# Attention on one core: the product of the output with the reciprocal denominators on GpSimd, last in its slot, in place of VectorE

## The chip, the cores and the metric

The kernel runs on one core of a Trainium2 chip. The metric is the device time of one execution in microseconds (us). The profiler names the engines PE (TensorE, with PEld for its weight loads), DVE (VectorE), ACT (ScalarE), POOL (GpSimd) and SP (SyncE, which here only issues DMAs).

## The reference, cut to what matters

The reference runs two layers on an input of shape 2 x 96 x 256 x 256. The first layer normalizes, cuts the image into overlapping windows of 16 x 16 pixels with a step of 14, applies attention in each window, adds the windows back and averages where they overlap, and then runs a convolutional MLP. The second layer clusters patches. The change touches the attention of the first layer alone:

```python
q = (y @ wq).reshape(b * n, ps * ps, HEADS, hd_q).transpose(0, 2, 1, 3)
...
scores = jnp.einsum('bhnd,bhmd->bhnm', q, k) / jnp.sqrt(jnp.float32(hd_q))
attn = jax.nn.softmax(scores, axis=-1)
out = jnp.einsum('bhnm,bhmd->bhnd', attn, v)
out = out.transpose(0, 2, 1, 3).reshape(b * n, ps * ps, c)
tok = out @ wproj + tok
```

There are 19 x 19 = 361 window positions, 4 heads, 256 tokens in a window, 24 value channels to a head. The softmax is divided out late: the kernel forms the unnormalized output and the denominators together, and multiplies by the reciprocals of the denominators before the projection with `wproj`.

## The kernel before

The kernel is a row of stages, one after the other. The change lies in `stage_attend`. One pair is one window position with the windows of both images (512 tokens in all), and every engine runs its own loop over the 361 pairs, written as a software pipeline by `pipeline`: in step t an engine works on pairs t+2 to t-2. The order in which an engine does its work is the order in which its code is written, and semaphores alone tie the engines together. `after(engine, semaphore, per, t, k)` waits until the semaphore has reached t * per + k.

For pair t, TensorE makes q and k (L529, from the staged window `xw`), the scores for the maxima (L481, eight units), the scores again in the transposed form with the maxima subtracted (L491, four units), the unnormalized output with the denominators in `psO` (L503), and the projection `p_mm` (L564, which reads `rcp`). VectorE takes the maxima (L656), turns them into `nmx`, which TensorE transposes (L518, the first instruction of a step), and makes the rest `rest` that is left of q and k after their first bfloat16 part (L674). ScalarE copies `psO` to `os` (L596). VectorE then spreads each head's denominator over that head's rows (a shuffle, L681, from `os` to `rcp`). ScalarE makes reciprocals of it in two passes over `rcp`, a logarithm (L601) and an exponential (L603), counted by `d_rcp`. VectorE multiplies `os` by `rcp` into `rcp` (L687, counted by `o_n`), and TensorE projects it (L564, counted by `p_mm`).

GpSimd runs in slots, 19 to a strip of windows and 19 strips. In the slot of pair p it does `split(p - 1)` (L742, L744: the second and third bfloat16 part of q and k, for which SP then issues 12 transfers into `qs` and `ks`, L462 and L465), `stage(p)` (L732: copies the window into `xw`, which L529 of that pair reads), and `gather` for pair p - 5 (L762, L763 or L765: adds the projected window into the strip `av`). Some slots have more work behind them: in seven slots of a strip GpSimd issues a load of the next strip (L717) ahead of the slot and a store of the last one (L722) behind it, and one load more stands behind these; `finish` halves the overlaps of the strip before in three parts (part 0, L770, behind slot 1; part 1, L770, L789 and L798, behind slot 4; part 2, L809, behind slot 5). In the first strip there are the loads alone.

In TensorE's step t, L529 is for pair t + 2 and L564 for pair t - 2. So GpSimd's slot of pair p = t + 2 holds what L529 of step t needs.

Of the kernel before, what the change touches and what calls it, by code (L numbers as in the profile page):

```python
# [20 lines left out]
ALU = mybir.AluOpType  # L21
# [65 lines left out]
def after(eng, s, per, t, k=0):  # L87

    v = t * per + k
    if not isinstance(v, int) or v > 0:  # L90
        eng.wait_ge(s, v)
# [280 lines left out]
def stage_attend(nc, e):  # L372
# [11 lines left out]
    NP = NSTRIP * NSTRIP  # L384
# [7 lines left out]
    with ExitStack() as ctx:  # L392
# [4 lines left out]
        def sem(name):  # L397
            return nc.alloc_semaphore(f"at_{name}")
# [20 lines left out]
        os_ = sb("os", [P, T2])  # L419
        rcp = sb("rcp", [P, T2])  # L420
# [13 lines left out]
        t_mm, t_exp, pv_mm, o_sb, spread, d_ln, d_rcp, o_n, p_mm, p_sb, acc, fin = (  # L434
            sem(n) for n in ("t_mm", "t_exp", "pv_mm", "o_sb", "spread", "d_ln", "d_rcp", "o_n", "p_mm", "p_sb", "acc", "fin"))
# [184 lines left out]
        def _(dve):  # L620
# [38 lines left out]
            def step(t, m, has):  # L659
# [22 lines left out]
                if has(t):  # L682
                    reduce(t, 4)
                    reduce(t, 5)
                if has(t - 2):
                    after(dve, d_rcp, 1, t - 2, 1)
                    nc.vector.tensor_tensor(rcp[:], os_[:], rcp[:], ALU.mult).then_inc(o_n, 1)  # L687
                if has(t):
                    reduce(t, 6)
                    reduce(t, 7)  # L690
# [9 lines left out]
        def _(pool):  # L700
            FIN = 5
            LAG = 5
# [3 lines left out]
            def fixed(v):  # L706
                return isinstance(v, int)
# [29 lines left out]
            def split(p):  # L737

                part = one(parts, p % 2)
                after(pool, qk_rest, 1, p, 1)  # L740
                after(pool, qk_lo, 1, p)
                nc.gpsimd.tensor_copy(part[:, 1, :], rest[:]).then_inc(qk_mid, 1)  # L742
                after(pool, qk_mid, 1, p, 1)
                nc.gpsimd.tensor_tensor(part[:, 2, :], rest[:], part[:, 1, :], ALU.subtract).then_inc(qk_lo, 1)  # L744

            def gather(i, j):

                p = i * NW + j
                opening, closing = fixed(j) and j == 0, fixed(j) and j == NW - 1
                after(pool, p_sb, 1, p, 1)  # L750
                after(pool, acc, 2, p)
                if opening and not (fixed(i) and i < 2):
                    after(pool, a_out, 16 * STORES, i, -16 * STORES)
                    after(pool, fin, FIN, i, -1)
                seen = 0 if opening else PS - 2 if closing else PS - STEP
                col = LAST if closing else j * STEP
                strip_ = one(av, i % 2)
                o3 = pw[:].rearrange("c (r w) -> c r w", w=PS)
                pool.nop().then_inc(e.passed, 1)
                if seen:  # L760
                    both = strip_[:, :, bass.ds(col, seen)]
                    nc.gpsimd.tensor_tensor(both, both, o3[:, :, 0:seen], ALU.add).then_inc(acc, 1)  # L762
                    nc.gpsimd.tensor_copy(strip_[:, :, bass.ds(col + seen, PS - seen)], o3[:, :, seen:]).then_inc(acc, 1)  # L763
                else:
                    nc.gpsimd.tensor_copy(strip_[:, :, 0:PS], o3).then_inc(acc, 2)  # L765
# [46 lines left out]
            def slot(i, j):  # L812

                p = i * NW + j
                if not fixed(p) or 1 <= p <= NP:
                    split(p - 1)
                if not fixed(p) or p < NP:
                    stage(i, j)
                if not fixed(p) or p >= LAG:
                    if fixed(j) and j < LAG:  # L820
                        gather(i - 1, NW - LAG + j)
                    else:
                        gather(i, j - LAG)

            def strip(i):

# [1014 lines left out]
```

## Time and profile before

| what | us |
|---|---|
| median of 3 runs (9518.53 to 9526.84) | 9520.23 |
| profiled execution, its own time | 9547.47 |
| its span | 9545.9 |
| first and last transpose L518 in the profile's attention | 788.0 and 4277.3 |
| mean length of one product L687 on VectorE | 0.69 |

The span is the time from the first to the last instruction of one profiled execution. Rows of the trace give a start in us from the beginning of the span, a duration, the engine, the line and the tiles, and in brackets how long the engine had been idle before and what ended that.

### The profile page before, as it was taken

To read this page: it belongs to the slowest core of one execution; us is meant where nothing else is said; L and a number is where in the kernel's file an instruction comes from. 1 tells how busy PE (TensorE), PEld (TensorE's weight loads), DVE (VectorE), ACT (ScalarE), POOL (GpSimd) and SP (SyncE) were. 2 spreads that over 40 slices of the span, in tenths; PEclk is the share of its full clock that TensorE was granted. 3 is DMA by queue.
4 is the path that set the end of the run, shared out by engine and by line. 5 is a ranking of instruction groups with operands and counts; after the bars stand their busy time and mean duration, and the time that the engine had idled before them with its cause. 6 is when DMAs were issued, how large, how long until landed. Compare 5 with 4: busy or idle time off the path is not lost. (4 is left out here: it accounts for less than half of the span.)

```text
span 9545.9 us, 166288 instructions
## 1 busy us (share of the span) xinstructions
PE 8184.8 (86%) x46897; PEld 4117.1 (43%) x46897; DVE 6041.2 (63%) x11948; ACT 5463.1 (57%) x8674; POOL 2031.3 (21%) x2821
## 2 busy tenths in 40 slices
PE   2979999999999999996888799976666999979998
PEld 0325555555555555542222255532222555545554
DVE  6347777777777777773444366643334777757776
ACT  2976777777777777776999822221112444434444
POOL 0003444444444444431000022223331000000000
PEclk9989999999999999998999999987777999989999
DMA  7663333343333334325777699999995211112220
GB/s 268 198 181 95 120 116 106 110 122 109 105 118 119 106 108 124 110 73 155 200 200 200 176 297 307 309 273 271 266 274 157 53 30 49 40 40 53 53 53 27
DMA packets 1102803, 1376.83 MB, mean 144 GB/s; under 512 B 120978, under 2 KB 892114, under 8 KB 1083922
## 3 DMA queue, kind: packets, MB, share of 16 engines
q1 hardware_dynamic: 835536, 1149.79, 41.8%
q0 software_dynamic: 30672, 110.12, 4.4%
q10 hardware_dynamic: 236530, 116.22, 4.1%
q8 instruction: 21, 0.34, 0.0%
q14 instruction: 44, 0.36, 0.0%
HBM read 655.91 MB, written 432.93 MB: 114 GB/s over the span
## 5 line engine op out<-in xcount | busy, mean ns | idle before, releaser
L656 DVE TENSOR_REDUCE at_mx<-at_psS 128x2 f32<-128x512 f32 x2888 | 1890.8, 685 | 110.0 <-PE at_psS L481 38.6
L579 ACT ACTIVATE at_pr<-at_psT 128x1024 f32<-128x1024 f32 x1444 | 1438.9, 1024 | 470.8 <-PE at_psT L491 470.7
L481 PE MATMUL at_psS<-at_ks,at_qs 96*128 96x256 bf16 x5776 | 1001.6, 275 | 46.9 <-DVE at_mx L656 3.2
L491 PE MATMUL at_psT<-at_qs,at_ks 98*128 98x256 bf16 x5776 | 874.7, 273 | 44.3 <-DMA at_qs<-at_nmt 43.6
L1261 PE MATMUL ct_ps<-ct_zin,ct_w 96*96 96x512 f32 x1024 | 624.5, 778 | 321.6 <-DVE ct_out L1300 285.4
L1137 PE MATMUL cv_ps<-cv_hin,cv_band 128*128 128x390 f32 x2304 | 777.5, 496 | 82.5 <-POOL cv_band L1125 73.0
L503 PE MATMUL at_psO<-at_pr,at_vs 128*32 128x256 f32 x11552 | 773.6, 385 | 2.1 <-ACT at_pr L579 2.1
L1175 DVE TENSOR_TENSOR cv_z<-cv_d,cv_hin 64x1152 f32<-64x1152 f32 x384 | 545.4, 1420 | 303.6 <-ACT cv_d L1154 297.7
L481 PEld LDWEIGHTS at_psS<-at_ks,at_qs 96*128 96x128 bf16 x5776 | 481.8, 98 | 550.8 <-DVE at_mx L656 428.0
L491 PEld LDWEIGHTS at_psT<-at_qs,at_ks 98*128 98x128 bf16 x5776 | 529.2, 97 | 266.9 <-issue 205.5
L1571 ACT ACTIVATE cl_fsq<-cl_ps_p 128x512 f32<-128x512 f32 x512 | 305.7, 597 | 544.5 <-PE cl_ps_p L1448 544.5
L1137 PEld LDWEIGHTS cv_ps<-cv_hin,cv_band 128*128 128x128 f32 x2304 | 429.4, 190 | 430.8 <-POOL cv_band L1125 65.0
L1274 ACT ACTIVATE ct_res<-ct_xin,ct_shift,ct_gain 96x1024 f32<-96x1024 f32 x128 | 151.7, 1232 | 783.8 <-DMA ct_ain<-attended 783.8
L1448 PE MATMUL cl_ps_p<-cl_g,cl_wft 97*128 97x512 f32 x1024 | 553.8, 624 | 44.6 <-ACT cl_g L1565 44.6
L1154 ACT ACTIVATE cv_d<-cv_ps,cv_bias 128x1170 f32<-128x1170 f32 x192 | 237.3, 1236 | 600.2 <-PE cv_ps L1137 582.3
L1125 POOL COPY cv_band<-cv_bandr 128x256 f32<-128x256 f32 x192 | 199.5, 1039 | 1789.5 <-DMA cv_bandr<-taps_padded 1766.7
L1448 PE MATMUL cl_ps_p<-cl_g,cl_wvt 97*128 97x512 f32 x1024 | 577.5, 648 | 0.3
L969 PE MATMUL ex_ph<-ex_yt,ex_w1n 96*96 96x512 f32 x1024 | 489.3, 600 | 85.1 <-ACT ex_hid L1004 85.0
L1300 DVE TENSOR_TENSOR ct_out<-ct_ps,ct_res 96x512 f32<-96x512 f32 x256 | 159.7, 680 | 611.7 <-DMA x<-ct_out 562.6
L564 PE MATMUL at_psM<-at_rcp,at_wp 128*96 128x512 f32 x722 | 398.9, 634 | 166.8 <-DVE at_rcp L687 166.8
L1261 PEld LDWEIGHTS ct_ps<-ct_zin,ct_w 96*96 96x96 f32 x1024 | 213.6, 216 | 732.2 <-issue 429.3
L503 PEld LDWEIGHTS at_psO<-at_pr,at_vs 128*32 128x32 f32 x11552 | 301.5, 109 | 486.8 <-ACT at_pr L579 284.3
(205 smaller groups left out, 14615.3 us busy)
## 6 DMA issues: line engine op xcount, KB each, us to landing
at_qs<-at_parts SPq DMA_DIRECT2D x2166, 64.0 KB, 2.5
at_ks<-at_parts SPq DMA_DIRECT2D x2166, 64.0 KB, 2.5
hidden<-ex_hid SPq DMA_DIRECT2D x144, 792.0 KB, 7.3
cv_hin<-hidden SPq DMA_DIRECT2D x192, 594.0 KB, 5.4
hidden_sum<-cv_z ACTq DMA_DIRECT2D x192, 576.0 KB, 6.0
ct_zin<-hidden_sum SPq DMA_DIRECT2D x126, 768.0 KB, 17.5
at_ys<-y_normed POOLq DMA_DIRECT2D x152, 384.0 KB, 5.3
stats_xin<-x SPq DMA_DIRECT2D x24, 2048.0 KB, 7.2
```

The source lines that it names most:

```text
L481: mm = nc.tensor.matmul(psS[:, u % 2, (h % 2) * TOK:(h % 2 + 1) * TOK], qs[0:KQ, m, h, b * TOK + nt * P:b * TOK + nt * P + P], ks[0:KQ, m, ...
L491: mm = nc.tensor.matmul(psT[:, u % 2, h % 2, kt * TOK:(kt + 1) * TOK], ks[0:KM, m, h, b * TOK + kt * P:b * TOK + kt * P + P], qs[0:KM, m, ...
L503: mm = nc.tensor.matmul(psO[h * VW:(h + 1) * VW, b * TOK:(b + 1) * TOK], vs[:, m, b * 2 + kt, h * VW:(h + 1) * VW], pr[:, 2 * b + h // 2, ...
L564: nc.tensor.matmul(psM[0:C, :], wp[:], rcp[:], start=True, stop=True).then_inc(p_mm, 1)
L579: nc.scalar.activation(pr[:, u].rearrange("p h k n -> p h (k n)"), psT[:, u % 2, :, :], ACT.Exp).then_inc(t_exp, 1)
L656: nc.vector.tensor_reduce(mx[:, 2 * hp:2 * hp + 2, b * 2 + nt], psS[:, u % 2, :].rearrange("p (h k) -> p h k", h=2), AX.X, ALU.max).then_i ...
L969: nc.tensor.matmul(ph[:, k % 2, :], w1n[:, k % 2 * C:(k % 2 + 1) * C], yt[:, o, s * T:(s + 1) * T], start=True, stop=True).then_inc(h_mm, 1)
L1137: mm = nc.tensor.matmul(ps[:, m % 2, j, 0:JN * NO].rearrange("p (k b o) -> p (k b) o", k=JN, b=B), band[:, m, sh].rearrange("p s r -> p (s ...
L1175: nc.vector.tensor_tensor(z[rows, m].rearrange("p k b w -> p (k b) w"), d[rows, m % 2].rearrange("p j (q o) -> p (j q) o", o=WB + 1)[:, :, ...
L1261: mm = nc.tensor.matmul(ps[:, s, :], w2[:, k, :], zin[:, m, k, :, s, :], start=(k == 0), stop=(k == G - 1))
L1448: nc.tensor.matmul(ps_p[:, u % 2, :], w[:, f * P:(f + 1) * P], g[:, m, h * T:(h + 1) * T], start=True, stop=True).then_inc(S["p_mm"], 1)
L1571: nc.scalar.activation(fsq[:, m, f, h * T:(h + 1) * T], ps_p[:, u % 2, :], ACT.Square).then_inc(S["f_sq"], 1)
```

## The change

The product of `os` and `rcp` leaves VectorE's step and becomes a function `divide` on GpSimd. It is called last in a slot, behind `gather`: in the slot of pair p for pair p - 4, so that in the slot of p = t + 2 it makes the product of pair t - 2. It waits for the same semaphore, `d_rcp`, and counts the same one, `o_n`. Nothing else changes.

```diff
@@ -682,9 +682,6 @@
                 if has(t):
                     reduce(t, 4)
                     reduce(t, 5)
-                if has(t - 2):
-                    after(dve, d_rcp, 1, t - 2, 1)
-                    nc.vector.tensor_tensor(rcp[:], os_[:], rcp[:], ALU.mult).then_inc(o_n, 1)
                 if has(t):
                     reduce(t, 6)
                     reduce(t, 7)
@@ -742,6 +739,11 @@
+            def divide(p):
+
+                after(pool, d_rcp, 1, p, 1)
+                nc.gpsimd.tensor_tensor(rcp[:], os_[:], rcp[:], ALU.mult).then_inc(o_n, 1)
@@ -821,6 +823,8 @@
                         gather(i - 1, NW - LAG + j)
                     else:
                         gather(i, j - LAG)
+                if not fixed(p) or LAG - 1 <= p < NP + LAG - 1:
+                    divide(p - (LAG - 1))
```

On VectorE, in the loop's step, the shuffle, the four maxima behind it and the product stood like this before (line numbers of the kernel before):

```order
L681 STREAM_SHUFFLE at_rcp<-at_os 128x512
L91 REGISTER_ALU
L656 TENSOR_REDUCE at_mx<-at_psS 128x2
L91 REGISTER_ALU
L656 TENSOR_REDUCE at_mx<-at_psS 128x2
L687 TENSOR_TENSOR at_rcp<-at_os,at_rcp 128x512
L91 REGISTER_ALU
L656 TENSOR_REDUCE at_mx<-at_psS 128x2
L91 REGISTER_ALU
L656 TENSOR_REDUCE at_mx<-at_psS 128x2
L693 TENSOR_SCALAR at_nmx<-at_mx 128x16
```

And they stand like this in the changed kernel, whose lines behind the product have numbers lower by three:

```order
L681 STREAM_SHUFFLE at_rcp<-at_os 128x512
L91 REGISTER_ALU
L656 TENSOR_REDUCE at_mx<-at_psS 128x2
L91 REGISTER_ALU
L656 TENSOR_REDUCE at_mx<-at_psS 128x2
L91 REGISTER_ALU
L656 TENSOR_REDUCE at_mx<-at_psS 128x2
L91 REGISTER_ALU
L656 TENSOR_REDUCE at_mx<-at_psS 128x2
L690 TENSOR_SCALAR at_nmx<-at_mx 128x16
```

The product is gone from between the maxima, and the last two maxima follow the first two directly.

On GpSimd, in the loop of the seven slots with a load and a store, the end of a slot's `gather` and what follows stood like this before (the next slot's `split`, L742, follows the load):

```order
L762 TENSOR_TENSOR at_av<-at_av,at_pw 96x32x2
L763 ISA
L763 COPY at_av<-at_pw 96x32x14
L91 REGISTER_ALU
L722 ISA
L722 DMA attended<-at_av 96x2x512
L843 REGISTER_ALU
L843 COMPARE_AND_BRANCH
```

In the changed kernel (L764 and L765 are `gather`, L746 is the product, L719 the store):

```order
L764 TENSOR_TENSOR at_av<-at_av,at_pw 96x32x2
L765 ISA
L765 COPY at_av<-at_pw 96x32x14
L91 REGISTER_ALU
L746 TENSOR_TENSOR at_rcp<-at_os,at_rcp 128x512
L91 REGISTER_ALU
L719 ISA
L719 DMA attended<-at_av 96x2x512
L847 REGISTER_ALU
L847 COMPARE_AND_BRANCH
```

The product stands behind `gather` and ahead of the store, of the loop's next load and of the next slot's `split` and `stage`.

On GpSimd, behind slot 4 of a strip, where part 1 of `finish` follows, there stood before:

```order
L763 COPY at_av<-at_pw 96x32x2
L91 REGISTER_ALU x2
L770 TENSOR_TENSOR at_av<-at_av,at_half 96x32x3x2
L789 TENSOR_TENSOR at_av<-at_av,at_half 96x32x14
L91 REGISTER_ALU
L798 ISA
L798 TENSOR_TENSOR at_av<-at_av 96x512
```

And in the changed kernel (L772, L791 and L800 are `finish`):

```order
L765 COPY at_av<-at_pw 96x32x2
L746 TENSOR_TENSOR at_rcp<-at_os,at_rcp 128x512
L91 REGISTER_ALU x2
L772 TENSOR_TENSOR at_av<-at_av,at_half 96x32x3x2
L791 TENSOR_TENSOR at_av<-at_av,at_half 96x32x14
L91 REGISTER_ALU
L800 ISA
L800 TENSOR_TENSOR at_av<-at_av 96x512
```

The part of `finish` comes behind the product, and the next slot's `split` behind both.

## Rows read from the trace of the kernel before

**Rows 1.** Page, each engine's busy us (share of the span) and instructions.

```profile
PE 8184.8 (86%) x46897; PEld 4117.1 (43%) x46897; DVE 6041.2 (63%) x11948; ACT 5463.1 (57%) x8674; POOL 2031.3 (21%) x2821
```

**Rows 2.** Page's costliest groups (busy, mean ns | idle before), then the waits.

```profile
L491 PE MATMUL at_psT<-at_qs,at_ks 98*128 98x256 bf16 x5776 | 874.7, 273 | 44.3 <-DMA at_qs<-at_nmt 43.6
...
L564 PE MATMUL at_psM<-at_rcp,at_wp 128*96 128x512 f32 x722 | 398.9, 634 | 166.8 <-DVE at_rcp L687 166.8
...
DVE at_nmt L665 <- PE at_psM L518: 473.0, 361, 2.0
```

**Rows 3.** Timeline of one step: start us, duration us, engine, line.

```profile
3016.33 0.63 ACT L603 ACTIVATE at_rcp<-at_rcp 128x512 f32<-128x512 f32 x1
...
3017.00 0.69 DVE L687 TENSOR_TENSOR at_rcp<-at_os,at_rcp 128x512 f32<-128x512 f32 x1 [0.47 <-ACT at_rcp L603]
...
3017.74 1.10 PE L564 MATMUL at_psM<-at_rcp,at_wp 128*96 128x512 f32 x2 [0.37 <-DVE at_rcp L687]
...
3020.32 0.23 PE L518 MATMUL at_psM<-at_identb,at_nmx 128*32 128x128 bf16 x1
...
3020.94 1.10 PE L529 MATMUL at_psM<-at_xw,at_wqk 97*128 97x512 f32 x2
...
3025.93 0.64 ACT L603 ACTIVATE at_rcp<-at_rcp 128x512 f32<-128x512 f32 x1
```

**Rows 4.** Timeline of the same step: VectorE's rest, GpSimd's slot.

```profile
3013.30 0.68 DVE L674 TENSOR_TENSOR at_rest<-at_psM,at_parts 128x512 f32<-128x512 f32 x1
...
3014.30 0.60 POOL L742 CAST at_parts<-at_rest 128x512 f32 x1 [1.88 <-DVE at_rest L674]
...
3016.20 0.73 POOL L732 COPY at_xw<-at_ys  x2
...
3020.42 0.56 POOL L763 COPY at_av<-at_pw 96x448 f32 x1
```

**Rows 5.** GpSimd's groups by form; its first copies, the TensorE instruction after them.

```profile
L798 POOL TENSOR_TENSOR at_av<-at_av x30 | 37.5, 1269 | 4.3 <-POOL at_av L789 4.3
...
L809 POOL TENSOR_TENSOR at_av<-at_av,at_half 96x512 f32 x30 | 30.5, 1036 | 0.0
...
713.30 2.04 PE L529 MATMUL at_psM<-at_xw,at_wqk 97*128 97x512 f32 x2 [37.84 <-POOL at_xw L732]
...
712.41 0.74 POOL L732 COPY at_xw<-at_ys 97x256 f32<-97x256 f32 x2 [10.26 <-DMA at_ys<-y_normed]
```

**Rows 6.** Timeline of GpSimd behind slots; last, a group by form.

```profile
2617.59 0.24 POOL L763 COPY at_av<-at_pw 96x64 f32 x1
...
2622.22 0.61 POOL L742 CAST at_parts<-at_rest 128x512 f32 x1
...
2626.99 0.61 POOL L765 COPY at_av<-at_pw 96x512 f32 x1 [1.67 <-ACT at_pw L614]
2627.57 2.03 POOL L809 TENSOR_TENSOR at_av<-at_av,at_half 96x512 f32 x2
...
2646.81 0.56 POOL L763 COPY at_av<-at_pw 96x448 f32 x1
...
2648.85 0.64 POOL L717 DMA_DIRECT2D at_ys<-y_normed  x1 [0.59 <-issue]
...
L770 POOL TENSOR_TENSOR at_av<-at_av,at_half 96x896 f32 x15 | 25.2, 1681 | 5.1 <-POOL at_av L763 5.1
```

**Rows 7.** Timeline of SP's queue in the same step.

```profile
3016.42 3.73 SPq L462 DMA_DIRECT2D at_qs<-at_parts  x6
3020.20 4.02 SPq L465 DMA_DIRECT2D at_ks<-at_parts  x6
```

**Rows 8.** Timeline of TensorE; then windows: us, busy by engine, PEclk, DMA.

```profile
3946.95 0.61 PE L491 MATMUL at_psT<-at_qs,at_ks 98*128 98x256 bf16 x4 [1.55 <-DMA at_qs<-at_nmt]
...
3948.00:3951.50 3.50, 3.50 (x20) 2.55 (x19) 2.10 (x4) 3.47 (x6) 0.12 (x1) 0.60 0.24 82
...
3010.72:3020.32 9.60, 9.10 (x79) 5.16 (x78) 7.54 (x15) 7.14 (x10) 3.89 (x8) 1.00 0.46 121
```

## The prediction

> **What bounds the kernel now.** I read the page's list of costliest groups first, then the waits, then the order of time inside the attention stage. TensorE is busy for 86% of the span and VectorE for 63% [rows 1]. Inside the attention one repeat of the loop over pairs takes 9.60 us: ScalarE's second pass over `rcp` (its reciprocals) begins at 3016.33 and again at 3025.93 [rows 3]. TensorE works through nearly all of that. Its only regular idle time stands before the projection `p_mm` (L564): 0.37 us in the step shown, 166.8 us in all, all of it ended by VectorE's product L687 [rows 2]. So in this stage TensorE's own order sets the pace, and the product is the one wait in it. VectorE itself waits 473.0 us for the transposes of TensorE, 1.31 us in each of 361 steps [rows 2]: it has time to spare.
>
> The chain around the product closes on itself [rows 3]. Reciprocals are ready at 3016.33 + 0.63 = 3016.96; the product runs from 3017.00 to 3017.69; `p_mm` starts at 3017.74, which is 0.78 us after the reciprocals. From there TensorE has no gap to the transpose L518 of the next step at 3020.32 (2.58 us), and the next reciprocals are ready at 3025.93 + 0.64 = 3026.57 (6.25 us later). 0.78 + 2.58 + 6.25 = 9.61, the step.
>
> **What is removed.** VectorE loses 361 products of 0.69 us and the 0.47 us of waiting before each [rows 3], 1.16 us a step. Behind them stand the last two maxima and the two instructions that make `nmx`, which the next transpose needs. VectorE now waits for that transpose, not the transpose for VectorE, so I count this relief at nothing. Were its cover gone, it would be worth up to 1.16 us a step.
>
> **The product on GpSimd, first cost: the wait of `p_mm`.** GpSimd has not run this product. It starts when ScalarE's semaphore arrives: GpSimd's cast L742 started 0.32 us after VectorE's L674 ended (3013.98 to 3014.30) [rows 4]; I take 0.33. Its length lies between 1.04 us (96x512, one operand repeated) and 1.27 us (96x512, both operands read in full) [rows 5]; partitions work side by side and both operands here are full, so I take 1.27. From GpSimd to TensorE, the copies ended at 712.41 + 0.74 = 713.15 and L529 started at 713.30: 0.15 us [rows 5]; VectorE to TensorE above took 0.05, the other bound. Together 0.33 + 1.27 + 0.15 = 1.75 us where 0.78 stood: 0.97 us longer. Nothing covers this, because TensorE's own row is full up to the wait. L564 stands 722 times, two passes to a product [rows 2]: 361 x 0.97 = **350 us**. The lower bound, with 1.04 and 0.05, is 0.64 a step or 231 us.
>
> **Second cost: what is queued behind the waiting instruction.** The product is last in a slot, and GpSimd comes to it long before the reciprocals are there: in the step shown it would be done with `gather` at 3020.98 and wait for those of 3026.57 [rows 3, 4]. Behind it stand, in order: the slot's DMA issues or a part of `finish` where there is one, then `split` (L742, L744), then `stage` (L732). `stage` feeds L529 of TensorE's next step. Before, `split` ran at 3014.30, as soon as L674 was done, and `stage` ended at 3016.93, 4.01 us ahead of L529 at 3020.94 [rows 3, 4]. Now both come after the product.
>
> From reciprocals to reciprocals over this path: 0.33 + 1.27 + 2.63 (L742 start to L732 end) + 0.15 + 5.63 (L529 to the next reciprocals, 3020.94 to 3026.57) = 10.01 us. Over `p_mm` it is 0.33 + 1.27 + 0.15 + 8.83 = 10.58. So a plain slot hides `split` and `stage` with 0.57 us to spare, and everything over 0.57 us that stands between the product and `split` stops TensorE at L529. It does not come back later, since TensorE is the chain:
> - A store and a load issued: from the end of L763 (2646.81 + 0.56) to the end of L717 (2648.85 + 0.64) 2.12 us [rows 6]. Stall 1.55. Seven slots in each of 17 strips: 119 x 1.55 = 184 us.
> - A load alone: 0.59 + 0.64 = 1.23 us [rows 6]. Stall 0.66, 17 + 8 times: 17 us.
> - `finish` part 1: L763 ended at 2617.83, `split` began at 2622.22 [rows 6]: 4.39 us, stall 3.82. Part 2: 2627.60 to 2629.60, stall 1.43. Part 0: 1.68 and 0.34 before it, stall 1.45 [rows 6]. 18 x 6.70 = 121 us.
>
> Sum **322 us**. Without any gap before a store or load it would be 1.29 instead of 2.12, and 99 us less. The 12 transfers that SP issues after `split` move too: in the step shown they run from 3016.42 to 3024.22 [rows 7]. `split` (1.90 us, from L742's start to L732's [rows 4]) now ends 0.33 + 1.27 + 1.90 = 3.50 us after the reciprocals, at 3020.46, so they come 4.2 us later, to 3028.4. Their first user is two steps on, after a transpose at about 3031.9, and a stall at L529 moves that user as well. I cost this at nothing; it has about 3 us less what the last one takes to land.
>
> **A gain.** TensorE now waits 43.6 us in all before L491 for the transfer of `nmt` [rows 2]; I put that down to the stores and loads it shares the DMA engines with, so to the DMA slots. A stall of 1.55 us at L529, ahead of L491, gives that transfer the time: **-44 us**.
>
> **Sum.** 350 + 322 - 44 = 628 us on the profiled execution's own 9547.5 us (span 9545.9): 10175. The median of the three runs before is 9520.2, 27 less, so I forecast 10148, **10150 us**. The bounds above (231 for 350, 99 less) take the sum to 410, that is 9930; the likeliest case has 10030 to 10230 as its own range.
>
> **Rivals.**
>
> *The clock falls in the new waits.* TensorE's granted clock is 1.00 in a plain stretch, but just after a wait of 1.55 us before L491 at 3946.95 it was 0.60 on average over 3.5 us in which TensorE was busy throughout [rows 8], so 1.4 us of full-speed work was lost. The levels are 2.4 and 1.2 GHz. The wait of 0.37 us in the plain step did not do this. The new waits are 1.34 us before `p_mm` and 1.55 in the DMA slots, near the row that did. If a fall follows each wait of `p_mm`, 361 x 1.4 = 505 us are added, less what the stalls at L529 take up (119 + 36 + 18 slots at 1.4, 25 at 0.66: 259): 246. If every second does, 123. I give 10330 us, between these. For it speaks the row; against it that the wait lies below the one that fell. The Trainium skill, "TensorE: Matmul & The Clock Gate", section "HAM oscillation — how this bites in real kernels", says that a loop whose waits leave TensorE idle can throttle it anew in each round; by that rule this rival would be the forecast, and one row of the trace agrees with it.
>
> *Only the wait of `p_mm` grows.* If GpSimd's queue is hidden after all, because a stall lets the other engines catch up, 350 us are left: 9870 us. Against it: L529 follows `stage`, and the 5.63 us behind L529 hold no idle time to give back.
>
> *Not slower.* VectorE's 1.16 us would have to bring the reciprocals earlier; they begin with VectorE's shuffle. The point is 0.97 us: from there on the product on GpSimd costs nothing, and GpSimd, free earlier too, holds nothing up. At 1.16 the result is 0.19 x 361 = 69 us under before, 9451 us. For it: VectorE is 63% busy and has a wait in each step. Against it: that wait is 1.31 us for TensorE's transpose, so VectorE already follows TensorE and the shuffle's source is TensorE's product. The Trainium skill, "Perfetto Trace Analysis", section "Optimizing Scalar/DVE Operations", says that moving work even to GpSimd may make sense where VectorE is saturated; the rows show it is not, so the rule's condition is not met here.
>
> **Chances.** The forecast 0.55; the falling clock 0.25; only the wait of `p_mm` 0.12; not slower 0.03; a further bound not seen above, SP's transfers above all, 0.05 and longer. The range 9960 to 10430 leaves out the 9870 case, the not slower one and the far end of the last, 2 in 10. Under 0.2% (19 us) a measurement of this kernel tells nothing from no change; every case but one is far beyond it. Faster 0.02, same 0.01, slower 0.97.
>
> **What would show it.** Right: product about 1.27 us on GpSimd; TensorE's wait before L564 about 520 us in all, released by GpSimd; a new wait before L529 released by `at_xw` of about 320 us, in 11 of 19 slots of a strip; plain steps of about 10.6 us, 12.1 with store and load, 14.4 after `finish` part 1; no wait left for `nmt`. Wrong: a product far from 1.27 us, no wait at L529, waits before the maxima's products for `qs` and `ks`, or a granted clock well below 1.00 in the stage.

## The result and the profile after

The changed kernel takes 9928.33 us (median of 4 runs, 9901.16 to 9940.77), the kernel before on the same chip 9519.38 us (9504.06 to 9526.84). The ratio is 1.0428, with a 95% interval of 1.0403 to 1.0453: 409 us slower. The forecast was 10150 us, with a range down to 9960. The direction is right; the size is 222 us too large and the time lies 32 us below the range.

The profiled execution took 9901.16 us. First the page, with the same lines as in [rows 1] and [rows 2]:

```profile
PE 8243.4 (83%) x46897; PEld 4126.7 (42%) x46897; DVE 5944.3 (60%) x11587; ACT 5500.4 (56%) x8674; POOL 2452.5 (25%) x3182
...
L746 POOL TENSOR_TENSOR at_rcp<-at_os,at_rcp 128x512 f32<-128x512 f32 x361 | 456.3, 1264 | 1945.5 <-ACT at_rcp L603 1945.5
L491 PE MATMUL at_psT<-at_qs,at_ks 98*128 98x256 bf16 x5776 | 878.5, 274 | 1.1 <-ACT at_pr L579 0.7
...
L564 PE MATMUL at_psM<-at_rcp,at_wp 128*96 128x512 f32 x722 | 398.5, 634 | 366.5 <-POOL at_rcp L746 366.5
...
L529 PE MATMUL at_psM<-at_xw,at_wqk 97*128 97x512 f32 x722 | 412.6, 654 | 219.6 <-POOL at_xw L729 218.7
```

The product takes 1.264 us on GpSimd. TensorE's wait before `p_mm` (L564) is now ended by it and grew from 166.8 to 366.5 us. There is a second wait that was not there, before L529 (219.6 us, nearly all ended by `stage`, L729; 37.5 of them stand before the first L529 of the stage, as 37.8 did before the change). The wait of L491 for `nmt` is gone (43.6 before). All three are the places that the prediction named; the sizes differ.

Now the attention from its first transpose to its last, first of before and then of after (time, busy time of PE, PEld, DVE, ACT, POOL, granted clock, share of DMA, GB/s). The first transpose of before starts at 738.1; the 788.0 in the table ahead is a slip, and no number was worked out from it.

```profile
738.10:4277.30 3539.20, 3290.86 (x27683) 1855.81 (x27683) 2728.16 (x5395) 2567.16 (x3591) 1493.98 (x2515) 1.00 0.36 110
```

```profile
728.30:4672.30 3944.00, 3354.41 (x27682) 1868.17 (x27682) 2633.33 (x5036) 2607.61 (x3591) 1907.71 (x2874) 0.99 0.30 99
```

The stage grew by 404.8 us, close to the 409 between the medians. (Outside it the two profiled executions differ by some 50 us in the other direction, in code that the change does not touch; their own times differ by 354.) The granted clock was 0.99 over the stage, where it was 1.00.

The timeline of after shows a plain step, then the slot behind `finish` part 1, then a slot with a store and a load. L518 marks the beginning of each step.

```profile
3020.41 0.63 ACT L603 ACTIVATE at_rcp<-at_rcp 128x512 f32<-128x512 f32 x1
...
3021.12 1.26 POOL L746 TENSOR_TENSOR at_rcp<-at_os,at_rcp 128x512 f32<-128x512 f32 x1 [5.71 <-ACT at_rcp L603]
...
3022.44 1.10 PE L564 MATMUL at_psM<-at_rcp,at_wp 128*96 128x512 f32 x2 [0.98 <-POOL at_rcp L746]
...
3025.01 0.23 PE L518 MATMUL at_psM<-at_identb,at_nmx 128*32 128x128 bf16 x1
...
3035.23 0.23 PE L518 MATMUL at_psM<-at_identb,at_nmx 128*32 128x128 bf16 x1
...
3039.36 1.12 PE L529 MATMUL at_psM<-at_xw,at_wqk 97*128 97x512 f32 x2 [3.36 <-POOL at_xw L729]
...
3040.84 1.94 PE L503 MATMUL at_psO<-at_pr,at_vs 128*32 128x256 f32 x16
...
3050.55 0.23 PE L518 MATMUL at_psM<-at_identb,at_nmx 128*32 128x128 bf16 x1
...
3062.17 0.23 PE L518 MATMUL at_psM<-at_identb,at_nmx 128*32 128x128 bf16 x1
...
3068.65 1.27 POOL L746 TENSOR_TENSOR at_rcp<-at_os,at_rcp 128x512 f32<-128x512 f32 x1 [5.01 <-ACT at_rcp L603]
3069.86 0.68 POOL L719 DMA_DIRECT2D attended<-at_av  x1
...
3070.72 0.64 POOL L714 DMA_DIRECT2D at_ys<-y_normed  x1 [0.18 <-issue]
3071.36 0.62 POOL L739 CAST at_parts<-at_rest 128x512 f32 x1
...
3072.55 0.23 PE L518 MATMUL at_psM<-at_identb,at_nmx 128*32 128x128 bf16 x1
...
3074.06 1.12 PE L529 MATMUL at_psM<-at_xw,at_wqk 97*128 97x512 f32 x2 [0.74 <-POOL at_xw L729]
...
3083.68 0.23 PE L518 MATMUL at_psM<-at_identb,at_nmx 128*32 128x128 bf16 x1
```

What the reader is to see:

- **Plain step.** From 3025.01 to 3035.23, 10.22 us, where it was 9.60. The reciprocals are ready at 3020.41 + 0.63 = 3021.04, the product starts 0.08 us later and ends at 3022.38, and `p_mm` starts 0.06 us behind it: 1.40 us from the reciprocals to `p_mm`. Before it was 0.78 [rows 3]. 0.62 x 361 = 224 us.
- **Store and load.** From 3072.55 to 3083.68, 11.13 us, 0.91 more than a plain step. From the product's end (3069.92) to `split` (L739, 3071.36) 1.44 us pass; 2.12 were forecast.
- **Behind `finish` part 1.** From 3035.23 to 3050.55, 15.32 us, 5.10 more. L529 waited 3.36 us, and after that the clock fell: L503 takes 1.94 us for what takes 1.07 in other steps. This is the commonest length of that step; six of them take 16.2 to 16.6 us. Behind part 2 the step is 11.62 (1.40 more), behind part 0 it is 11.26 (1.04 more).

A sum over the stage: before, 3539.2 - 360 x 9.60 = 83 us stood over the plain steps; after, 3944.0 - 360 x 10.22 = 265 us. So 405 = 223 (plain steps) + 265 (new stalls and what is left of others) - 83 (the old ones).

Part of the 265 is the clock. It fell 23 times in the stage, against twice before: behind part 1 of `finish` in 17 strips (after waits of 3.1 to 3.4 us at L529), behind 4 of 17 parts 2 (waits of 1.1 to 1.2 us), and in two of three slots whose load was issued 2.1 us late, 96 steps apart, for a reason that the rows don't show (waits of 2.6 us). Weighted by time the stage lost 54 us of full-speed clock to it, against 8 before. After the 135 waits of 0.5 to 0.9 us it did not fall.

### The profile page after: what moved, and what is told of

The parts are those of the page before. It is cut to its first block and busy times, and to the rows that moved or that the text cites. A ratio compares the mean times of both kernels' runs of the same rounds, so it can differ in the third digit from the quotient of the medians.

```text
span 9899.6 us, 166542 instructions
## 1 busy us (share of the span) xinstructions
PE 8243.4 (83%) x46897; PEld 4126.7 (42%) x46897; DVE 5944.3 (60%) x11587; ACT 5500.4 (56%) x8674; POOL 2452.5 (25%) x3182
## 5 line engine op out<-in xcount | busy, mean ns | idle before, releaser
L656 DVE TENSOR_REDUCE at_mx<-at_psS 128x2 f32<-128x512 f32 x2888 | 1913.3, 688 | 430.4 <-PE at_psS L481 376.0
L746 POOL TENSOR_TENSOR at_rcp<-at_os,at_rcp 128x512 f32<-128x512 f32 x361 | 456.3, 1264 | 1945.5 <-ACT at_rcp L603 1945.5
L491 PE MATMUL at_psT<-at_qs,at_ks 98*128 98x256 bf16 x5776 | 878.5, 274 | 1.1 <-ACT at_pr L579 0.7
L503 PE MATMUL at_psO<-at_pr,at_vs 128*32 128x256 f32 x11552 | 793.1, 393 | 2.3 <-ACT at_pr L579 2.3
L564 PE MATMUL at_psM<-at_rcp,at_wp 128*96 128x512 f32 x722 | 398.5, 634 | 366.5 <-POOL at_rcp L746 366.5
L491 PEld LDWEIGHTS at_psT<-at_qs,at_ks 98*128 98x128 bf16 x5776 | 535.6, 98 | 215.1 <-issue 149.3
L665 DVE COPY at_nmt<-at_psM 32x128 bf16<-32x128 bf16 x361 | 76.7, 212 | 864.8 <-PE at_psM L518 864.8
L529 PE MATMUL at_psM<-at_xw,at_wqk 97*128 97x512 f32 x722 | 412.6, 654 | 219.6 <-POOL at_xw L729 218.7
```

The costliest lines, as they stand in the source:

```text
L491: mm = nc.tensor.matmul(psT[:, u % 2, h % 2, kt * TOK:(kt + 1) * TOK], ks[0:KM, m, h, b * TOK + kt * P:b * TOK + kt * P + P], qs[0:KM, m, ...
L503: mm = nc.tensor.matmul(psO[h * VW:(h + 1) * VW, b * TOK:(b + 1) * TOK], vs[:, m, b * 2 + kt, h * VW:(h + 1) * VW], pr[:, 2 * b + h // 2, ...
L529: nc.tensor.matmul(psM[:], wqk[:], xw[:, n % 2, :], start=True, stop=True).then_inc(qk_mm, 1)
L656: nc.vector.tensor_reduce(mx[:, 2 * hp:2 * hp + 2, b * 2 + nt], psS[:, u % 2, :].rearrange("p (h k) -> p h k", h=2), AX.X, ALU.max).then_i ...
L746: nc.gpsimd.tensor_tensor(rcp[:], os_[:], rcp[:], ALU.mult).then_inc(o_n, 1)
```

## Experiments

The letters of the theories are those of the texts that were on record before each run. Theory A is the prediction's: the product's length on GpSimd is paid before `p_mm`, what is queued behind it is paid at L529, and VectorE's relief is worth nothing.

**The product between `stage` and `gather`** (for pair p - 5 in the slot of p, so that `split` and `stage` stand ahead of it):

```diff
                 if not fixed(p) or p >= LAG:
+                    divide(p - LAG)
                     if fixed(j) and j < LAG:
...
-                if not fixed(p) or LAG - 1 <= p < NP + LAG - 1:
-                    divide(p - (LAG - 1))
```

> The product stays on GpSimd but is called between stage and gather, for pair p - 5 in the slot of p, so that nothing of the next pair is queued behind its wait. Theory A (two costs: a longer wait of p_mm in every step, and stalls at L529 from what is queued behind the product): the stalls go, the longer wait stays. 0.62 us x 361 = 224 us over before, about 9745 us (9715 to 9775), with no wait before L529 released by at_xw and the wait before L564 still about 1.0 us. Rival B (the queue costs little, nearly all of the loss is the product's own length): 9900 to 9930 us. Rival C (the queue is all of it): 9500 to 9540 us.

Measured 9837.66 us (9805.76 to 9846.9), ratio 1.0313 (1.0279 to 1.0347). Groups of TensorE, then a row of the waits (us, times, longest):

```profile
L564 PE MATMUL at_psM<-at_rcp,at_wp 128*96 128x512 f32 x722 | 403.1, 640 | 406.9 <-POOL at_rcp L746 406.9
L529 PE MATMUL at_psM<-at_xw,at_wqk 97*128 97x512 f32 x722 | 399.3, 635 | 37.6 <-POOL at_xw L729 36.7 <-ACT at_vs L607 0.8
```

```profile
PE at_psT L491 <- DMA at_qs<-at_nmt: 96.4, 108, 1.9
```

The wait at L529 is back at its old 38 us, and the wait before `p_mm` stays: the two costs are separate, as theory A has it. The plain step is 10.22 us. But the time is above the range of A, by two things that were not reckoned with. The wait for `nmt` came back and is now 96.4 us, and `p_mm` waits 406.9 us instead of 366.5, because behind a part of `finish` GpSimd itself comes late to the product (2.42 us of waiting in one such step). So 91 us of the 409 are bought back, not 180.

**A second product on GpSimd** (the kernel before, whose product stays on VectorE, with a product of constants at the changed place; its result is not used):

```diff
+            def divide(p):
+
+                after(pool, d_rcp, 1, p, 1)
+                after(pool, dum_n, 1, p, 1)
+                nc.gpsimd.tensor_tensor(dum[:], e.ident[:].unsqueeze(1).to_broadcast([P, 4, P]), e.ident[:].unsqueeze(1).to_broadcast([P, 4, P]), ALU.mult).then_inc(dum_n, 1)
...
+                if not fixed(p) or LAG - 1 <= p < NP + LAG - 1:
+                    divide(p - (LAG - 1))
```

> The kernel before, with the product on VectorE, and beside it on GpSimd a product of the same size of constants into a spare bfloat16 tile, at the changed kernel's place and with its wait for the reciprocals. This leaves the queue behind the wait and takes the longer wait of p_mm away. Theory A: GpSimd's path from reciprocals to reciprocals is 0.08 + 1.1 to 1.26 + 2.63 + 0.06 + 5.63 = 9.5 to 9.66 us, so plain steps stay near 9.6 and the slots with DMA issues or finish stall: about 1.4 us in 119 slots, 1.6, 5.6 and 2.0 us behind the three parts of finish in 18 strips, less some 80 us of old delays: about 9780 us (9700 to 9830). Rival B (the queue costs little): 9520 to 9560 us.

Measured 10070.98 us (10070.16 to 10079.35), ratio 1.0569 (1.054 to 1.0597): 240 us over the range of theory A. A group of GpSimd, then the timeline of TensorE in a slot with a store and a load:

```profile
L752 POOL TENSOR_TENSOR at_dum<-ident 128x512 bf16<-128x512 f32 x361 | 557.6, 1545 | 2000.8 <-ACT at_rcp L605 2000.8
```

```profile
2998.34 1.12 PE L531 MATMUL at_psM<-at_xw,at_wqk 97*128 97x512 f32 x2 [1.49 <-POOL at_xw L734]
...
2999.62 1.55 PE L505 MATMUL at_psO<-at_pr,at_vs 128*32 128x256 f32 x16
```

The queue's cost is there by itself, so that it costs nothing is ruled out. But the product took 1.545 us, not 1.26 (a run below bears on this); with that, the queue is the bound in every step (9.92 us in a plain one). The slots with a store and a load made L531 (L529 of before) wait about 1.5 us, and after rather more than half of the waits of 1.4 to 1.8 us (78 of 132) the clock fell (steps of 12.5 to 12.9 us beside steps of 11.2 to 11.5; clock of the stage 0.94). Here the rival of the falling clock is seen at work, far more than in the changed kernel.

**No product at all** (the kernel before without it; `p_mm` reads the reciprocals alone, so the multiplication by the attention's output is left out):

```diff
-                    after(pe, o_n, 1, t - 2, 1)
+                    after(pe, d_rcp, 1, t - 2, 1)
...
-                    after(act, o_n, 1, t - 2)
+                    after(act, d_rcp, 1, t - 2)
...
-                if has(t - 2):
-                    after(dve, d_rcp, 1, t - 2, 1)
-                    nc.vector.tensor_tensor(rcp[:], os_[:], rcp[:], ALU.mult).then_inc(o_n, 1)
```

> The kernel before without the product: the projection reads the reciprocals themselves, as soon as ScalarE has made them. The output leaves out the multiplication by the attention's output. Theory A (VectorE's relief is worth nothing beyond the wait of p_mm that it ends): the 166.8 us of that wait go, no more: about 9355 us (9340 to 9400). Rival (VectorE's freed 1.16 us a step bring the reciprocals earlier): reciprocals less than 6.1 us after the transpose L518, and below 9300 us.

Measured 9387.11 us (9382.69 to 9393.11), ratio 0.9853 (0.9827 to 0.988), inside the range. The timeline of one step:

```profile
3012.95 0.63 ACT L603 ACTIVATE at_rcp<-at_rcp 128x512 f32<-128x512 f32 x1
3013.49 0.57 ACT L607 COPY at_vs<-at_psM 128x512 f32<-128x512 f32 x1
...
3014.20 1.07 PE L564 MATMUL at_psM<-at_rcp,at_wp 128*96 128x512 f32 x2 [0.21 <-ACT at_vs L607]
```

VectorE has lost its product and its wait here, and the reciprocals come no earlier: 6.25 us after L518 as before. `p_mm` can start 0.62 us after the reciprocals (3013.58 to 3014.20), when ScalarE's copy of `psM` has ended, instead of 0.78. So the product on VectorE costs the step no more than 0.16 to 0.19 us, and that is all that a faster product could give in a plain step (9.41 us here).

**A second wait on GpSimd's product** (the changed kernel; the wait is always met, but an instruction that has two waits gives one of them to an instruction ahead of it in the loops):

```diff
                 after(pool, d_rcp, 1, p, 1)
+                after(pool, o_n, 1, p)
```

> The changed kernel, whose product on GpSimd gets a second wait that is always satisfied (for its own earlier products). In the loops the wait for the reciprocals then stands on a register instruction ahead of the product instead of on the product. Theory D (the prediction priced GpSimd's start and its DMA issues from rows in which GpSimd's sequencer itself was waiting, and the wait on the product lets the sequencer run ahead): the product starts about 0.3 us after the reciprocals instead of 0.08, and a store with a load takes up to 2.1 us behind it instead of 1.44; 0.2 to 0.25 x 340 = 70 to 85 us and 0.3 to 0.7 x 119 = 35 to 80 us: 10035 to 10095 us. Rival E (GpSimd starts at 0.08 us because it has been idle for 5 us by then, wherever the wait stands): 9930 us, unchanged.

Measured 9992.69 us (9987.37 to 10005.48), ratio 1.049 (1.0461 to 1.052), some 60 us over the changed kernel. The timeline of a slot with a store and a load:

```profile
3111.58 1.26 POOL L747 TENSOR_TENSOR at_rcp<-at_os,at_rcp 128x512 f32<-128x512 f32 x1 [5.06 <-ACT at_rcp L603]
3112.78 0.68 POOL L719 DMA_DIRECT2D attended<-at_av  x1
...
3113.76 0.64 POOL L714 DMA_DIRECT2D at_ys<-y_normed  x1 [0.30 <-issue]
```

The reciprocals were ready at 3111.42, so the product starts 0.16 us behind them instead of 0.08, and `split` starts 1.56 us behind the product instead of 1.44. The direction is D's, the size about half of it, and the time lies under D's range: the way the wait is written is worth 60 us here, and does not alone account for the 0.33 and the 2.12 of the prediction.

**The old work given back to VectorE, in three ways.** To the changed kernel comes an instruction on VectorE whose result is not used: a product of constants at the old place behind the old wait; a maximum over the same constants there; and the product of constants without a wait and one maximum earlier.

```diff
+                if has(t - 2):
+                    after(dve, d_rcp, 1, t - 2, 1)
+                    nc.vector.tensor_tensor(dum[:], e.ident[:].unsqueeze(1).to_broadcast([P, 4, P]), e.ident[:].unsqueeze(1).to_broadcast([P, 4, P]), ALU.mult)
```

> The changed kernel, with a product of constants into a scratch tile put on VectorE where the old product stood, waiting for the reciprocals as that did (its result is not used). So VectorE gets its old work and its old wait back, and everything else stays as changed. Theory A (VectorE's relief is worth nothing, it waits 2.8 us for the transpose in each step): within 15 us of the changed kernel, 9928 (9905 to 9945). Rival F (the relief bought some of the time that the forecast had too much, up to 0.2 us a step): 9960 to 10000.

Measured 10164.54 us (10154.53 to 10167.29), ratio 1.0662 (1.0637 to 1.0686): some 230 us over the changed kernel, and beyond both theories. So there were two more runs.

```diff
+                if has(t - 2):
+                    after(dve, d_rcp, 1, t - 2, 1)
+                    nc.vector.tensor_reduce(dum[:, 0, 0:4], e.ident[:].unsqueeze(1).to_broadcast([P, 4, P]), AX.X, ALU.max)
```

> The changed kernel with VectorE loaded again as in the run with the product of constants on VectorE (10164.5 us; there GpSimd's product took 1.77 us instead of 1.26), at the same place and behind the same wait, but with a maximum over a constant tile, which reads one operand in place of two (its result is not used). Theory J (two instructions with two operands in SBUF, one on VectorE and one on GpSimd, hinder each other; the work of VectorE as such costs nothing): GpSimd's product 1.26 again, within 20 us of the changed kernel, 9928 (9905 to 9950). Rival F (VectorE's time is worth something by itself): GpSimd's product may be 1.26, but the time stays at 10050 to 10170.

```diff
                 if has(t):
                     reduce(t, 4)
+                if has(t) and has(t - 2):
+                    nc.vector.tensor_tensor(dum[:], e.ident[:].unsqueeze(1).to_broadcast([P, 4, P]), e.ident[:].unsqueeze(1).to_broadcast([P, 4, P]), ALU.mult)
+                if has(t):
                     reduce(t, 5)
```

> The changed kernel with the same product of constants on VectorE as in the run that took 10164.5 us, but without its wait and one maximum earlier, so that it ends some 0.4 us before GpSimd's product begins (left out in the first two and last two steps of the stage; its result is not used). Theory J (the two hinder each other only while both run): GpSimd's product 1.26, 9928 (9905 to 9960). Rival F (VectorE's relief is worth it wherever it stands): 10050 to 10170.

Measured 9946.57 us (ratio 1.0452, 1.0419 to 1.0485) and 9936.52 us (1.0436, 1.0401 to 1.0471): both are the changed kernel's time, whose ratio is 1.0428. The timelines of the three, in the order of the diffs:

```profile
2988.07 0.69 DVE L688 TENSOR_TENSOR at_dum<-ident 128x512 bf16<-128x512 f32 x1 [0.47 <-ACT at_rcp L604]
2988.11 1.77 POOL L750 TENSOR_TENSOR at_rcp<-at_os,at_rcp 128x512 f32<-128x512 f32 x1 [4.97 <-ACT at_rcp L604]
```

```profile
3021.96 0.69 DVE L688 TENSOR_REDUCE at_dum<-ident 128x4 bf16<-128x512 f32 x1 [0.47 <-ACT at_rcp L604]
3022.01 1.27 POOL L750 TENSOR_TENSOR at_rcp<-at_os,at_rcp 128x512 f32<-128x512 f32 x1 [4.98 <-ACT at_rcp L604]
```

```profile
3021.66 0.68 DVE L686 TENSOR_TENSOR at_dum<-ident 128x512 bf16<-128x512 f32 x1
...
3022.85 1.26 POOL L750 TENSOR_TENSOR at_rcp<-at_os,at_rcp 128x512 f32<-128x512 f32 x1 [4.98 <-ACT at_rcp L604]
```

GpSimd's product takes 1.77 us when VectorE works on two operands at the same moment, 1.27 beside a maximum over one operand of the same length, and 1.26 when the two-operand product is over before it begins. So VectorE's time is worth nothing, as predicted (theory J, against F), and what the first run showed is the two engines hindering each other: 0.51 us for each product, 0.50 x 361 = 181 us in plain steps. Most of the rest is the clock, which fell 63 times in that stage (127 us of full-speed clock lost, against 54); the waits at L529 are shorter there (190.4 us, against 218.7 in the changed kernel). The maximum also writes less than the product (128x4 against 128x512), and these runs don't separate that from its reading less. The 1.545 us in the run with a second product on GpSimd fit the same cause, as VectorE's own product ran beside it for 0.65 us in every step; how long that product of constants takes alone was not measured. The Trainium skill, "SBUF — State Buffer", section "Who interferes with whom", says that a VectorE instruction with two inputs in SBUF contends with a GpSimd instruction that reads SBUF, and that a reduction does not; the three runs agree (1.77, 1.27 and 1.26 us). It also calls the ports that the two share an exclusive lock. A GpSimd product held until VectorE's ended would lose 0.65 us here (2988.11 to 2988.76); it lost 0.51.

**Halves.** The product and `p_mm` are cut into two halves of 256 columns, first with the product last in GpSimd's slot:

```diff
-                    after(pe, o_n, 1, t - 2, 1)
+                    after(pe, o_n, 2, t - 2, 1)
...
-                    nc.tensor.matmul(psM[0:C, :], wp[:], rcp[:], start=True, stop=True).then_inc(p_mm, 1)
+                    nc.tensor.matmul(psM[0:C, 0:TOK], wp[:], rcp[:, 0:TOK], start=True, stop=True)
+                    after(pe, o_n, 2, t - 2, 2)
+                    nc.tensor.matmul(psM[0:C, TOK:], wp[:], rcp[:, TOK:], start=True, stop=True).then_inc(p_mm, 1)
...
-                nc.gpsimd.tensor_tensor(rcp[:], os_[:], rcp[:], ALU.mult).then_inc(o_n, 1)
+                for h in range(2):
+                    c = slice(h * TOK, (h + 1) * TOK)
+                    nc.gpsimd.tensor_tensor(rcp[:, c], os_[:, c], rcp[:, c], ALU.mult).then_inc(o_n, 1)
```

> The changed kernel, product last in the slot, but in two halves with a projection in two halves. Theory A (two chains run side by side and the longer one sets each step): the chain through the projection loses 0.49 us, the one through split, stage and L529 nothing (rather 0.06 more for the second start). Some 163 plain steps and 25 with a load alone gain 0.45, the other slots nothing: 75 us under the changed kernel, 9850 (9820 to 9885). Rival I (the two costs simply add in every step): 0.49 x 361 = 177 us under it, 9750 (9730 to 9775).

Measured 9974.05 us (9958.7 to 9983.68), ratio 1.0461 (1.0435 to 1.0488): no gain, which neither theory had. The timeline of a plain step, then of TensorE in a slot with a store and a load:

```profile
2993.70 1.41 POOL L750 TENSOR_TENSOR at_rcp<-at_os,at_rcp 128x256 f32<-128x256 f32 x2 [5.12 <-ACT at_rcp L605]
...
2995.16 0.67 PE L566 MATMUL at_psM<-at_rcp,at_wp 128*96 128x256 f32 x2
...
3109.83 1.13 PE L529 MATMUL at_psM<-at_xw,at_wqk 97*128 97x512 f32 x2 [1.14 <-POOL at_xw L731]
...
3111.11 1.91 PE L503 MATMUL at_psO<-at_pr,at_vs 128*32 128x256 f32 x16
```

The pattern of two chains is there: the plain step fell by 0.29 us to 9.93, and the step with a store and a load rose by 0.16 to 11.28, as the two halves take 1.41 us in place of 1.26. But the plain step won 0.29 and not 0.45 (the halves of the product are longer than 0.66, those of `p_mm` take 0.67), and the wait at L529 grew to 1.0 to 1.2 us in those slots and 1.3 behind part 0 of `finish`. After some of these the clock fell (20 of 106 such waits, in steps of 12.8 to 13.0 us); in the windows it was 0.51 over the 3 us that begin with L503 above. The changed kernel has waits of 0.5 to 0.9 us in these places, and no such step but for the three slots with the late load.

With the product between `stage` and `gather`, where nothing is queued behind it for L529, the same halves do win:

> The product on GpSimd ahead of gather, as in the run with the product between stage and gather, and in two halves with a projection in two halves. There the whole product put the projection 1.40 us after the reciprocals. Theory A (the chain through the projection): with halves of 0.66 us it ends at 0.08 + 1.32 + 0.06 + 0.55 = 2.01 us after them instead of 1.40 + 1.10 = 2.50; 0.49 x 361 = 177 us under the 9838 of that run: 9660 (9630 to 9720). Rival H (the slot of GpSimd is itself the bound there, through the stores and loads): 9780 to 9840.

Measured 9666.2 us (9660.64 to 9682.66), ratio 1.0139 (1.0117 to 1.0161), in the range of theory A. The plain step is 9.93 here too.

Last, the halves with the product left on VectorE (`p_mm` in halves as above):

```diff
-                    nc.vector.tensor_tensor(rcp[:], os_[:], rcp[:], ALU.mult).then_inc(o_n, 1)
+                    for h in range(2):
+                        c = slice(h * TOK, (h + 1) * TOK)
+                        nc.vector.tensor_tensor(rcp[:, c], os_[:, c], rcp[:, c], ALU.mult).then_inc(o_n, 1)
```

> The kernel before, with the product left on VectorE but made in two halves of 256 columns, and the projection in two halves that each wait for theirs. Theory A (the chain through the projection sets the step, but its earliest start is 0.62 us after the reciprocals, where ScalarE's copy of psM ends): the projection ends 0.62 + 1.10 = 1.72 us after the reciprocals instead of 0.78 + 1.10 = 1.88, 0.16 us less in each of 361 steps, 58 us under the kernel before: 9467 (9450 to 9485). Rival G (a second start on VectorE and a second wait on TensorE eat it): 9515 to 9535.

Measured 9403.61 us (9392.42 to 9416.16), ratio 0.9861 (0.9839 to 0.9884): faster than both kernels, and 46 us under the range of theory A. The timeline of a step, and the wait for `nmt`:

```profile
2989.08 0.63 ACT L605 ACTIVATE at_rcp<-at_rcp 128x512 f32<-128x512 f32 x1
...
2989.75 0.76 DVE L691 TENSOR_TENSOR at_rcp<-at_os,at_rcp 128x256 f32<-128x256 f32 x2 [0.46 <-ACT at_rcp L605]
...
2990.33 0.64 PE L564 MATMUL at_psM<-at_rcp,at_wp 128*96 128x256 f32 x2 [0.20 <-ACT at_vs L609]
...
2990.81 0.59 PE L566 MATMUL at_psM<-at_rcp,at_wp 128*96 128x256 f32 x2
```

```profile
PE at_psT L491 <- DMA at_qs<-at_nmt: 4.4, 5, 1.8
```

`p_mm` starts 0.62 us after the reciprocals (2989.71), released by ScalarE's copy and no longer by the product, and the plain step is 9.42 us: 0.18 x 361 = 65 us, where theory A had 58. The stage as a whole runs from 737.7 to 4162.2, 115 us less than before; the other 50 are stalls that went with it, 39 of them the wait for `nmt`. That part was not forecast.

## Why the prediction was wrong

The mechanism was the right one: where the two new waits stand, who ends them, in which slots, the product's length (1.27 forecast, 1.264 measured), the spare time of a plain slot (0.57 forecast; a distance of 1.44 us and a stall of 0.91 leave 0.53), VectorE's relief worth nothing, no wait left for `nmt` (though not for the reason given). What failed are the sizes of two terms; a third, the falls of the clock in the stalls, stood at nothing in the sum and came to some 46 us.

**The step "The product on GpSimd, first cost": 350 us forecast, 224 measured.** It took 0.33 us from the reciprocals to the product and 0.15 from the product to `p_mm`; the trace has 0.08 and 0.06. (0.25 + 0.09) x 361 = 123 of the 126 us. The 0.33 came from the gap between VectorE's L674 and GpSimd's L742 in the loop [rows 4]. That gap is no signal's travelling time. In the first slots of the stage, which are written out without a loop and so have fixed addresses, the same pair stands so in the kernel before:

```profile
909.13 0.68 DVE L674 TENSOR_TENSOR at_rest<-at_psM,at_parts 128x512 f32<-128x512 f32 x1
...
909.87 0.61 POOL L742 CAST at_parts<-at_rest 128x512 bf16<-128x512 f32 x1 [1.16 <-DVE at_rest L674]
```

There the start is 0.06 us after L674's end. The order of GpSimd's instructions says how the two differ (of the changed kernel, where L739 is the old L742; in brackets the semaphore that an instruction waits for):

```
L746 TENSOR_TENSOR at_rcp<-at_os,at_rcp 128x512 [waits at_d_rcp]
...
L91 REGISTER_ALU [waits at_qk_rest]
L739 ISA [waits at_qk_lo]
L739 COPY at_parts<-at_rest 128x512
```

In the loop, L739's waits stand on two instructions ahead of it that reckon its address, and the time for these follows the signal: in the row that the prediction read, they begin at 3014.02 and 3014.10, and the cast at 3014.30. The product needs no address of that kind and carries its wait itself. This row could have been read before; the nearest row was taken and not the one that is built alike. The run with a second wait, which puts one of two waits ahead of the product, moves its start from 0.08 to 0.16 us and costs 60 us, so this is shown in its direction, and not in its whole size.

**The step "Second cost", its first line: a stall of 1.55 us for a store and a load, 0.91 measured.** The 2.12 us between `gather` and the end of the load's issue held two gaps, of 0.59 us before the load [rows 6] and of 0.23 before the store:

```profile
2647.60 0.66 POOL L722 DMA_DIRECT2D attended<-at_av  x1 [0.23 <-issue]
```

After the product these are 0.18 and 0: during 1.26 us of product GpSimd gets through what it has to reckon for the store, which after a copy of 0.56 us it did not. In the slot shown above GpSimd's register instructions ahead of the store run from 3068.69 to 3069.90, within the product; in the kernel before the last of them starts at 2647.58, when the copy had ended at 2647.37. 119 x 0.64 = 76 us less. The prediction had this bound ("without any gap", 99 us less) and set it aside. A load alone, priced at a stall of 0.66 us, made its step only 0.11 us longer. `finish` came out near its sum: 1.04 + 5.10 + 1.40 = 7.54 us a strip against 6.70; the wait behind part 1 is shorter than forecast (3.36 us against 3.82), and most of the rest of the 5.10 is the fall of the clock that follows it.

**The step "A gain": -44 us forecast.** The 83 us that stood over the plain steps before are contained in the 265 after, so the new stalls are worth 182 us net where 322 - 44 = 278 were forecast. The wait for `nmt` did vanish, but the reason given for it, that a stall gives the transfer time, is not the one that the rows show. In the kernel before a store is issued right behind the transfer of `nmt`, and L491 waits:

```profile
2656.82 0.62 ACTq L586 DMA_DIRECT2D at_qs<-at_nmt  x1
2657.19 0.65 POOL L722 DMA_DIRECT2D attended<-at_av  x1 [0.22 <-issue]
...
2660.88 0.61 PE L491 MATMUL at_psT<-at_qs,at_ks 98*128 98x256 bf16 x4 [1.08 <-DMA at_qs<-at_nmt]
```

In the changed kernel store and load are issued behind the product, and so well ahead of that transfer (at 3069.86 and 3070.72 in the timeline above; the transposes L518 and with them the transfer come after 3072.55). In all seven kernels with a product last in GpSimd's slot this wait is at most 0.6 us; with the product ahead of `gather` it is 96.4 and, in halves, 49.8. But it is 4.4 us in the kernel with the halves on VectorE and 0.8 without any product, where GpSimd's order is the old one and no stall stands at L529. So a stall is not needed for it to go; that it turns on which of the two comes first by some tenths of a us fits, but was not tried by itself, and the cause stays open.

**The range.** The lower bounds of the two terms, written out in the prediction, lead to 9930 us, and 9928 was measured. The range ended at 9960, because the chances of the cases set it and not the bounds of the costs. (That the bound met the time so closely is luck in part: its 231 us had a product of 1.04 us and the slow start of 0.33, and met the 224 measured by other parts.)

**The rivals.** *The clock falls in the new waits*: for the most part not. The waits before `p_mm` are 0.98 us and nearly all of those in the DMA slots 0.5 to 0.9, with no fall behind them, and the clock of the stage is 0.99. It fell in the longer stalls behind parts 1 and 2 of `finish` and two late loads, for some 46 us more than before. The forecast of longer waits (1.34 and 1.55) came from the two terms that were too large; at 1.0 to 1.8 us the falls came, in part of the cases, in other runs. In the run with a product of constants on VectorE the waits before `p_mm` are 1.49 us, and the clock of the stage was 0.97: 63 falls in 361 steps, and not one in every second step. The loop that the Trainium skill, "TensorE: Matmul & The Clock Gate", section "HAM oscillation — how this bites in real kernels", describes as throttled in each round has waits of about 3 to 5 us. The changed kernel agrees behind part 1 of `finish` (15 of 15 waits of 3.4 us were followed by a fall) and, with waits of 0.98 us in its 361 steps and a clock of 0.99, is no such loop. For waits of 1.34 us the prediction stretched it, when it said that by that rule this rival would be the forecast. *Only the wait of `p_mm` grows*: no, L529 waits 219.6 us; the time that this rival gave, 9870, is the nearest of all for the wrong reason. *Not slower*: no; without its product VectorE brings the reciprocals no earlier (9387 us, 6.25 us after L518 as before).

## What to carry to other kernels

A gap between two instructions in a trace is the price of that pair, with the register and address instructions that stand between: before it is used as the handover of another instruction, look for a row in which the wait stands on the same kind of instruction, and keep the lower one as a bound of the range. Work moved off an engine that waits anyway gains nothing, and on the receiving engine what is queued behind it has to be counted by slots. When the step is a chain that closes on itself, cut the long instruction on it so that the next engine starts on the first half: here that gave 1.4% with the product on VectorE, nearly all that leaving out the product gives; with the product last in GpSimd's slot the plain step won 0.29 us, and longer stalls at L529 took it back.

## What the runs showed of the hardware that was not expected

- GpSimd's product of 128x512 takes 1.26 us alone and 1.77 us beside a VectorE instruction that reads two operands in SBUF; beside a maximum over one operand it takes 1.27. It works the other way too: VectorE's small second `nmx` instruction (128x16), which reads two, takes 0.176 us beside a DMA issue of GpSimd or nothing, 0.52 beside the cast of `split` and 0.96 to 1.02 beside a part of `finish` (medians in the changed kernel); its mean is 0.459 us there and 0.175 before.
- GpSimd starts 0.06 to 0.08 us after the end of the instruction that it waits for when the wait stands on the instruction itself, 0.16 when one of two waits stands ahead of it, and 0.32 when both stand on address and register instructions ahead of it.
- Falls of TensorE's granted clock after waits at L529: in the changed kernel none after 135 waits of 0.5 to 0.9 us, 4 after 17 of 1.1 to 1.2 us, and one after each of 15 of 3.4 us. In the run with halves last in the slot 20 of 106 waits of 1.1 to 1.3 us were followed by one, and in the run with a second product on GpSimd 78 of 132 of 1.4 to 1.8 us. The wait alone does not settle it: where a wait of 1.49 us before `p_mm` stands in each step as well (the product of constants on VectorE), 22 of 122 waits of 0.5 to 0.9 us were followed by one.
